# Scores in pairs of adjacent PSUM banks, one matmul per image sum, and full 128-column second row tiles in a two-layer vision transformer tower

### Which function is being tuned?

```python
tokens = einsum('npi,di->npd', patches, W_map) + b_map            # 197 rows with the class token, + positions
mean = jnp.mean(tokens, axis=(-2, -1)); var = jnp.var(tokens, axis=(-2, -1))   # of a whole image
x = (tokens - mean) / sqrt(var + eps) * ln_w + ln_b
q, k, v = per-head projections of x                                # 12 heads of 16
att = softmax(q @ k.T / 4); h = tokens + att @ v                   # tokenizer attention
h = h + (softmax(q2 @ k2.T / 4) @ v2) @ w_proj + b_proj            # second attention, on layernorm(h)
h = h + layernorm(((relu(layernorm(h) @ W1.T + b1)) @ W2.T + b2) @ Wo.T + bo) * gamma + beta
```

### What does the change do?

Scores go to two pairs of adjacent banks, one pair for each row tile, and one exponential reads a pair (two steps, 4 heads). The order in a quad becomes S S M S S M V M. The mean and variance sums of the two images take one matmul each, into unused columns of a maxima bank, and VectorE adds the two row tiles. In the embedding, the values, the projection and the feed-forward output the second row tile has 128 stationary columns instead of 69 (59 of them of no use), and one instruction takes both row tiles of an image out of PSUM. Both `down` jobs now use bank 0, and the second is issued five score steps later.

```diff
-ORDER = ["scores", "maxima", "scores", "maxima", "scores", "scores", "maxima", "values"]
+ORDER = ["scores", "scores", "maxima", "scores", "scores", "maxima", "values", "maxima"]
-RING = [2, 3, 4]
+PAIRS = [(1, 2), (3, 4)]
+MEAN, VAR = 400, 408
+MEAN_STEP, VAR_STEP = 8, 14
...
-        work = [bank(f"work{k}") for k in range(NBANK)]
-        sc_bank = [work[k] for k in RING]
+        sc_bank = [ctx.enter_context(nc.psum_tensor(f"sc_bank{k}", [P, 2, 512], F32)) for k in range(2)]
+        work = [bank("work0")] + [sc_bank[k][:, half, :] for k in range(2) for half in range(2)]
...
-                nc.scalar.copy(down[0:ROWS[0], 2 * b, :], work[k][0:ROWS[0], 0:D])
-                nc.scalar.copy(down[0:ROWS[1], 2 * b + 1, :],
-                               work[k][0:ROWS[1], D:2 * D]).then_inc(read[k], 1)
+                nc.scalar.copy(down[:, 2 * b:2 * b + 2, :].rearrange("p t d -> p (t d)"),
+                               work[k][:, 0:2 * D]).then_inc(read[k], 1)
...
-                    for j in range(4):
-                        hp, T = j // 2, j % 2
-                        step = 4 * q + j
-                        act.wait_ge(sc_full, STEPS * number + step + 1)
+                    for T, R in enumerate(ROWS):
+                        act.wait_ge(sc_full, STEPS * number + 4 * q + 2 * T + 2)
                         nc.scalar.activation(
-                            probs[0:ROWS[T], q % 2, T, 2 * hp:2 * hp + 2, :],
-                            sc_bank[step % len(RING)][0:ROWS[T], 0:2 * S].rearrange("p (h s) -> p h s", h=2),
+                            probs[0:R, q % 2, T, :, :].rearrange("p (k h) s -> p k h s", k=2),
+                            sc_bank[T][0:R, :, 0:2 * S].rearrange("p k (h s) -> p k h s", h=2),
                             ACT.Exp, scale=float(DH) ** -0.5).then_inc(exp_done, 1)
...
-                for T in range(2):
-                    R = ROWS[T]
-                    last = nc.vector.tensor_tensor(dst[0:R, 2 * b + T, :], work[k][0:R, T * D:(T + 1) * D],
-                                                   other(2 * b + T, T, R), ALU.add)
-                last.then_inc(read[k], 1)
+                nc.vector.tensor_tensor(dst[:, 2 * b:2 * b + 2, :],
+                                        work[k][:, 0:2 * D].rearrange("p (t d) -> p t d", t=2),
+                                        other, ALU.add).then_inc(read[k], 1)
...
-                if step < len(RING) and above(rings[step]):
-                    pe.wait_ge(read[RING[step]], rings[step])
-                if above(STEPS * number + step + 1 - len(RING)):
-                    pe.wait_ge(exp_done, STEPS * number + step + 1 - len(RING))
+                if q == 0 and half == 0:
+                    for k, count in rings(T):
+                        if above(count):
+                            pe.wait_ge(read[k], count)
+                pairs = 2 * QUADS * number + 2 * q + T
+                if half == 0 and above(pairs - 1):
+                    pe.wait_ge(exp_done, pairs - 1)
...
-                            last = nc.tensor.matmul(ps[0:ROWS[T], T * D:(T + 1) * D],
-                                                    xT_[half][:, b, COLS[T]], w[half],
+                            last = nc.tensor.matmul(ps[:, T * D:(T + 1) * D],
+                                                    xT_[half][:, whole_tile(b * S, T)], w[half],
...
-                for T in range(2):
-                    last = nc.tensor.matmul(ps[:, 0:IMGS], avg[0:ROWS[T], :], rhs(T),
-                                            start=T == 0, stop=T == 1)
-                last.then_inc(full[k], 1)
+                nc.tensor.matmul(mx_bank[0][:, at:at + 2 * IMGS], avg, rhs, start=True, stop=True).then_inc(done, 1)
...
-                        rows_times(B, "down", [hid], [down_w[:]])
+                    if B.c3 and step in (1, 6):
+                        rows_times(B, "down", [hid], [down_w[:]], (step // 4,))
```

More of the change, by code:

```diff
@@ L47 @@
 COLS = [slice(0, P), slice(P, S)]
+PAD = 2 * P - S
 NT = 2 * IMGS
@@ L70 @@
 NCONST = _at
-JOBS = [("down_0", "c3", 0), ("down_1", "c3", 1), ("ot1_0", "c1", 0), ("ot1_1", "c1", 1),
+JOBS = [("down_0", "c3", 0), ("down_1", "c3", 0), ("ot1_0", "c1", 0), ("ot1_1", "c1", 1),
         ("mt2", "c2", 2), ("ot1_2", "c1", 0),
[2 rows of a table removed]
[2 rows of a table added]
         ("ot2_0", "c2", 0), ("ot2_1", "c2", 1), ("mt1", "a", 2), ("ot2_2", "c2", 0),
[4 rows of a table removed]
-ORDER = ["scores", "maxima", "scores", "maxima", "scores", "scores", "maxima", "values"]
[4 rows of a table added]
+ORDER = ["scores", "scores", "maxima", "scores", "scores", "maxima", "values", "maxima"]
 AHEAD = QUADS
@@ L129, in last, with rings @@
         return k, self.before[k]
-    def rings(self, s):
+    def rings(self, s, pair):
         stop = [other for other, _, _ in JOBS].index(f"ot{s + 1}_0")
-        return [self.before[bank] + sum(self.has(unit) for _, unit, k in JOBS[:stop] if k == bank)
-                for bank in RING]
+        return [(bank, self.before[bank] + sum(self.has(unit) for _, unit, k in JOBS[:stop] if k == bank))
+                for bank in PAIRS[pair]]
     def after(self, times=1):
@@ L214, in vit_tower @@
         xw = xl = sb("xw_xl", [P, NT, D])
-        xT = [[sb(f"xT{s}{k}", [P, IMGS, S]) for k in "AB"] for s in (1, 2)]
-        aT = [sb(f"aT{k}", [P, IMGS, S]) for k in "AB"]
-        fT = [sb(f"fT{k}", [P, IMGS, S]) for k in "AB"]
+        xT = [[sb(f"xT{s}{k}", [P, W + PAD]) for k in "AB"] for s in (1, 2)]
+        aT = [sb(f"aT{k}", [P, W + PAD]) for k in "AB"]
+        fT = [sb(f"fT{k}", [P, W]) for k in "AB"]
         parts = [sb(f"parts{s}", [P, 3, PARTS, W], BF16) for s in (1, 2)]
@@ L541, in values @@
                     act.wait_ge(full[k], n)
-                    for T in range(2):
-                        R = ROWS[T]
-                        last = nc.scalar.copy(
-                            val[s][0:R, 2 * b + T, :, 0:DH],
-                            work[k][0:R, T * D:(T + 1) * D].rearrange("p (h d) -> p h d", h=HEADS))
-                    last.then_inc(read[k], 1)
+                    nc.scalar.copy(
+                        val[s][:, 2 * b:2 * b + 2, :, 0:DH].rearrange("p t h d -> p (t h) d"),
+                        work[k][:, 0:2 * D].rearrange("p (h d) -> p h d", d=DH)).then_inc(read[k], 1)
             def row_norm(k, src, dst, ready, u, done):
@@ L560, in evacuate, with beside_1, beside_2 @@
                     act.wait_ge(full[k], n)
-                    nc.scalar.copy(dst[half][0:rows, :, :].rearrange("p b s -> p (b s)"),
-                                   work[k][0:rows, 0:W]).then_inc(read[k], 1)
+                    nc.scalar.copy(dst[half][0:rows, 0:W], work[k][0:rows, 0:W]).then_inc(read[k], 1)
             def body(B):
                 i = B.i
[L567 to L572, removed]
+                def beside_1(pair):
+                    if B.c3 and pair in (1, 3):
+                        ffn_output(B, pair // 2)
+                def beside_2(pair):
+                    if B.c1 and pair == 1:
                         high_parts(B, 1, i, (2,))
@@ L592, in body @@
                 elif B.c1:
-                    beside_2(2)
+                    beside_2(1)
                 if B.a:
@@ L625, in _ @@
                 nc.vector.memset(val[s][:, :, :, DH:2 * DH], 1.0)
+            for t in (xT[0][0], xT[1][0], aT[0], hid):
+                nc.vector.memset(t[:, W:], 0.0)
+            nc.vector.memset(xin_flat[:, IMGS * CH * S:], 0.0)
             for t in (xT[0][1], xT[1][1], aT[1], fT[1]):
-                nc.vector.memset(t[DB:P, :, :], 0.0)
-            for t in (mv_img, *mv, tok_next, att, h2, down, yn, maxes):
+                nc.vector.memset(t[:], 0.0)
+            for t in (mv_img, dev_img, *mv, tok_next, att, h2, down, yn, maxes):
                 nc.vector.memset(t[:], 0.0)
@@ L636, in _ @@
             for t in (xT[0][1], xT[1][1], aT[1], fT[1]):
-                last = nc.vector.memset(t[DB:DB + 1, :, :], 1.0)
+                last = nc.vector.memset(t[DB:DB + 1, 0:W], 1.0)
             last.then_inc(zeroed, 1)
@@ L728, in embedded_images @@
                 i = B.i
[L729 to L739, removed]
+                if step == MEAN_STEP:
+                    dve.wait_ge(mean_full, i + 3)
+                    nc.vector.tensor_reduce(mean_img[:], mx_bank[0][:, MEAN:MEAN + 2 * IMGS].rearrange("p (t b) -> p b t", t=2),
+                                            AX.X, ALU.add).then_inc(mean_read, 1)
+                    dve.wait_ge(mean_read, i + 3)
+                    for T, R in enumerate(ROWS):
+                        nc.vector.tensor_tensor(dev_img[0:R, T, :], mv_img[0:R, T, :, 0], mean_img[0:R, :],
+                                                ALU.subtract).then_inc(dev_done, 1)
+                if step == MEAN_STEP + 1:
+                    dve.wait_ge(dev_done, 2 * (i + 3))
                     nc.vector.tensor_tensor(sq_img[:], dev_img[:], dev_img[:], ALU.mult).then_inc(sq_done, 1)
```

(84 more changed lines are left out.)

36 lines of the change are left out of this document (18 added, 18 removed), and 12 rows, old and new, of the table JOBS.

### What did one profiled run look like?

One profiled execution on the slowest core, in us unless ns is written; L12 is line 12 of the kernel. 1 busy time (PEld: TensorE's weight loads), 2 busy tenths in 40 slices (PEclk: granted clock), 3 DMA queues, 4 the chain that ended last, 5 costly groups with the idle time before them and its releaser, 6 DMA issues.

```text
span 4160.2 us, 118697 instructions
## 1 busy us (share of the span) xinstructions
PE 3979.1 (96%) x37256; PEld 2933.9 (71%) x37256; DVE 2844.3 (68%) x8798; ACT 2490.4 (60%) x6081; POOL 2117.6 (51%) x2759
## 2 busy tenths in 40 slices
PE   6999999999999999999999999999999999999986
PEld 4677777777777777777777777777777777777763
DVE  3676676677676776776776776776766766766762
ACT  1466666666666566566566666666666666666654
POOL 3454554554554555555555555555555555555532
PEclk8999999999999999999999999999999999999997
DMA  3445445545545545545544544554554554454431
GB/s 100 85 78 90 84 74 90 86 72 90 88 71 89 83 79 87 81 82 85 82 83 82 83 85 79 83 87 79 81 89 80 79 88 83 77 89 84 75 53 27
DMA packets 384896, 337.45 MB, mean 81 GB/s; under 512 B 51792, under 2 KB 376528, under 8 KB 376528
## 3 DMA queue, kind: packets, MB, share of 16 engines
q1 hardware_dynamic: 384848, 336.83, 49.3%
HBM read 81.23 MB, written 19.37 MB: 24 GB/s over the span
## 4 chain that ended last, share of the span: by engine, by line
PE 70%; DVE 9%; ACT 9%; issue 7%; POOL 3%; SPq 1%; DVEq 0%; DMA 0%; ACTq 0%; POOLq 0%
PE work L1030 12%; PE av_bank L944 11%; PE work L929 9%; PE mx_bank L893 9%; PE work L988 8%; PE work L999 7%; PE work L955 5%; ACT probs L511 3%; PE work L975 3%; DVE maxes L653 3%; PE work L1132 2%; PE work L1010 2%; ACT xn L553 2%; POOL rstd L400 2%; DVE bst L709 1%
## 5 line engine op out<-in xcount | busy, mean ns | idle before, releaser
L653 DVE TENSOR_REDUCE maxes<-mx_bank 128x2 f32<-128x394 f32 (+1 forms) x3072 | 1635.6, 559 | 653.2 <-PE mx_bank L893 640.2
L511 ACT ACTIVATE probs<-work 128x394 f32<-128x394 f32 (+1 forms) x3072 | 1333.8, 499 | 436.7 <-PE work L929 427.2
L893 PE MATMUL mx_bank<-stack_k,stack_q 96*128 96x197 bf16 (+1 forms) x6144 | 1020.8, 253 | 48.3 <-DVE maxes L653 19.7
L929 PE MATMUL work<-stack_q,stack_k 99*128 99x197 bf16 (+1 forms) x6144 | 959.8, 252 | 24.9 <-ACT probs L511 19.4
L383 POOL TENSOR_TENSOR parts<-rest,ones 128x394 bf16<-128x394 f32 x384 | 323.5, 842 | 967.8 <-DVE rest L696 967.8
L893 PEld LDWEIGHTS mx_bank<-stack_k,stack_q 96*128 96x128 bf16 (+1 forms) x6144 | 545.0, 107 | 303.6 <-DVE maxes L653 162.1
L929 PEld LDWEIGHTS work<-stack_q,stack_k 99*128 99x128 bf16 (+1 forms) x6144 | 524.6, 105 | 273.7 <-ACT probs L511 183.6
L944 PE MATMUL av_bank<-probs,val 128*32 128x197 f32 x12288 | 660.9, 336 | 9.6 <-ACT probs L511 1.3
L1030 PE MATMUL work<-const,xin 128*128 128x192 f32 (+1 forms) x3072 | 543.8, 327 | 0.7 <-DVE down_b L643 0.7
L1030 PEld LDWEIGHTS work<-const,xin 128*128 128x128 f32 (+1 forms) x3072 | 455.7, 166 | 27.8 <-DVE down_b L643 1.2
L944 PEld LDWEIGHTS av_bank<-probs,val 128*32 128x32 f32 x12288 | 321.8, 109 | 201.9 <-ACT probs L511 70.4
(11 more groups left out here) (120 smaller groups left out, 5879.0 us busy)
## 6 DMA issues: line engine op xcount, KB each, us to landing
xin<-x_dram SPq DMA_DIRECT2D x64, 1182.0 KB, 5.2
stack_q<-parts SPq DMA_DIRECT2D x768, 98.5 KB, 3.6
stack_k<-parts SPq DMA_DIRECT2D x768, 98.5 KB, 5.0
stack_q<-parts SPq DMA_DIRECT2D x768, 49.2 KB, 4.4
stack_k<-parts SPq DMA_DIRECT2D x768, 49.2 KB, 2.4
out_dram<-res SPq DMA_DIRECT2D x64, 192.0 KB
out_dram<-res SPq DMA_DIRECT2D x64, 103.5 KB
const<-const_dram SPq DMA_DIRECT2D x1, 3683.0 KB, 11.7
```

Source lines behind the costliest of these rows:

```text
L511: nc.scalar.activation(probs[0:ROWS[T], q % 2, T, 2 * hp:2 * hp + 2, :], sc_bank[step % len(RING)][0:ROWS[T], 0:2 * S].rearrange("p (h s) ...
L653: nc.vector.tensor_reduce(maxes[0:ROWS[T], 2 * b + T, h:h + 2], mx_bank[step % 2][0:ROWS[T], 0:2 * S].rearrange("p (h s) -> p h s", h=2), ...
L893: last = nc.tensor.matmul(mx_bank[step % 2][0:ROWS[T], h * S:(h + 1) * S], part(stack_q[s], KS, h0 + h, b, COLS[T]), part(stack_k[s], KS, ...
L929: last = nc.tensor.matmul(sc_bank[step % len(RING)][0:ROWS[T], h * S:(h + 1) * S], part(stack_k[s], KM, h0 + h, b, COLS[T]), part(stack_q[ ...
```

### What were the times without the change?

| what | value |
|---|---|
| time, median of 3 runs | 4164.66 us (4164.46 to 4165.16) |
| profiled execution: its time, its span | 4162.02 us, 4160.2 us |
| TensorE matmuls busy | 3979.1 us (96%) |
| VectorE, ScalarE, GpSimd busy | 2844.3 (68%), 2490.4 (60%), 2117.6 (51%) |
| mean granted TensorE clock | 0.987 |
| maxima on VectorE (L653), 3072 | 1635.6 us, 559 ns each |
| exponentials on ScalarE (L511), 3072 | 1333.8 us, 499 ns each |
| embedding matmuls (L1030), 128 and 69 stationary columns | 327 ns each, in both forms |
| TensorE idle before maxima, waiting for VectorE | 19.7 us |
| TensorE idle before scores, waiting for ScalarE | 19.4 us |

### What happened to the run time?

Change in run time: -0.34%.

The changed kernel took 4150.1 us (median of 6 runs, 4148.8 to 4151.51) against 4164.56 us: 0.9966 of the time before, 95% interval 0.9955 to 0.9978. It is faster by 14.5 us where 63 us were forecast.

A forecast was written before the change was run, and what follows sets the result against it. The prediction took TensorE, its matmuls busy 96% of the span, to bound the kernel. From 4165 us it took 83 us (scores' ring) and 25 us (image sums), added 45 us (late last maxima): 4102 us, range 4040 to 4160 us.

The forecast's parts named there:

- The second of two adjacent scores: In each quad, the second score step waits some 0.13 us for a bank; pairs should remove this, gaining 83 us.
- Merged instructions: Merged evacuations and exponentials relieve only ScalarE and VectorE, which have room, so they add nothing to the forecast gain.
- An image sum: Two sums a body, each 0.39 us, take half with one matmul instead of two, gaining 25 us.
- The late last maxima: At each core's end, maxima behind the values make TensorE wait some 0.35 us for the split, costing 45 us.
- The start of the first core: There `down_1` waits for `down_0` in the same bank; taken as even, with no term in the sum.
- The wider second tiles: Add nothing on TensorE, since an embedding matmul takes 327 ns with either number of stationary columns.
- The strongest way to the other side: Maxima bursts put VectorE behind, costing TensorE 0.2 us in each of twelve quads, 154 us, ending near 4256 us; slower 0.15.

### Why was the prediction wrong?

The direction was right and the time lay in the range, but the gain was a quarter of the forecast. **The main cause of the small outcome is that TensorE waits for VectorE to read the row maxima out of their two banks, and to split them behind the last one.** The change removes such waits in the plain quads and meets others around the image sums and at the end of each core. The number: with VectorE's reductions shortened from 561 to 355 ns the same change is worth 70.0 us (4114.36 to 4044.32 us), with full reductions 14.5 us.

A quad is four score steps with three maxima steps and one values block among them; a plain quad has no other work between. In each core one maxima step of 0.172 us moved from the start to the end, 22 us in all; "net" below leaves this move out.

- *The second of two adjacent scores waits for a bank of the ring of three; with pairs the wait goes: 83 us.* The size was right for a plain quad (2.27 to 2.12 us), the cause only in part. With the pairs and the old order the quads stayed at 2.263 to 2.273 us, as before. The gap was set by the third maxima step, which had to wait until VectorE had reduced the first; the scores' own wait lay within it. The new order, which sets the maxima further apart, took it away. The old trace showed it: a reduction ended at 2033.44 and the maxima step followed at 2033.50. With shortened reductions, the old kernel's quads fell only to 2.206 us, so a wait of about 0.09 us for the ring did lie below. That a plain quad gained what was forecast is thus in part luck.
- *Merged instructions relieve ScalarE and VectorE, which have room.* This is the step that failed: room in VectorE on average was taken to mean that TensorE does not wait for it. VectorE is busy 70% of the span, but a maxima bank is often asked for before it is read. In the first quad of a core, without values, two maxima steps are now neighbours, and the image sum between them waits although VectorE was idle before; behind it VectorE is late, as it has maxima, the mean's steps and a 0.61 us subtraction to do. 108 us were forecast for the quads and sums; starts and quads gave 70 us net. Nearly all of the missing 38 us lies in the second core from its start to the third values block: two plain-quad gains and two sums should have given 0.26 + 0.39 = 0.65 us a body, and net it was 0.07 us. With short reductions this stretch gave 63 us more.
- *An image sum (for the mean or the variance of an image) takes half: 25 us.* A sum now costs 0.24 us instead of 0.39 us, 2 x 64 x 0.15 = 19 us. The mean's sum, however, stands behind a maxima bank that VectorE has not read, and TensorE waits about 0.29 us there in each body, 64 x 0.29 = 19 us. With sums, wide tiles and merged evacuations alone, without pairs, merged exponentials and new order, the kernel took 4166.7 us, 1.001 of before (1.0 to 1.002).
- *The late last maxima cost 45 us at the core ends, all of it waiting for the split.* The size held (+44.8 us net), its make-up in part. A wait for VectorE's split of 0.27 us a core, where 0.35 us were forecast, makes 35 us of it. The rest is the values blocks, now parted by a maxima step: net they stand 0.23 us further apart in the first core, and 0.08 us closer in the second, where the kernel before already had a gap. Undoing it brought little: with the last maxima put back before the values the kernel took 4139.4 us, only 11 us less, with intervals that overlap, as TensorE then waited 0.40 us for VectorE ahead of them.
- *The start of the first core is even.* It gave 6 us net.
- *The wider second tiles add nothing.* Right for the embedding (327 to 330 ns), wrong for the values of the tokenizer, where a matmul has only 64 or 128 moving columns: +9.7 us with the transposes behind them. The timeline of TensorE there, before and then after (start, us, line, stationary and moving sizes):

```profile
2010.46 0.28 PE L1010 MATMUL work<-const,xT1B 128*69 128x64 f32 x2
2010.57 0.44 PE L1010 MATMUL work<-const,xT1A 128*128 128x128 f32 x2
```

```profile
2010.56 0.33 PE L1024 MATMUL sc_bank<-const,xT1B 128*128 128x64 f32 x2
2010.73 0.44 PE L1024 MATMUL sc_bank<-const,xT1A 128*128 128x128 f32 x2
```

  With 64 moving columns and 69 stationary ones the next matmul came after 0.11 us, with 128 stationary ones after 0.17 us.
- *The strongest way to the other side: maxima in bursts of three and 0.2 us of waiting in every quad, 4256 us.* The waiting is real, and it is what ate most of the gain, but it comes only where maxima steps are neighbours or VectorE has other work too; plain quads show none.

In sum: 63 us forecast, less 38 us of quads and sums, less 9 us of wide tiles and the rest, leaves the trace's 16 us.

The Trainium skill, on the page "Perfetto Trace Analysis" under "Optimization Strategy", says of a gap that repeats on the engine that should be saturated that it can mean too little PSUM for the next tile. The trace agrees: the 0.13 to 0.15 us gap recurred in each plain quad and ended when one of two maxima banks had been read. The Trainium skill, on the page "TensorE: Matmul & The Clock Gate" under "Weight-path perf modes — Fast Weight Load (FWL) and DoubleRow", says that the fast weight load is on with 128 weights and a type other than FP32. The loads of the embedding and of the scores and maxima fit it: f32 loads grew from 141 ns at 69 columns to 192 ns at 128 in the embedding, while bf16 loads of 128 columns (98 to 102 ns) were shorter than those of 69 (112 to 113 ns). No run here shows that this is the reason; bf16 loads of 36 columns took 97 to 99 ns too.

### What carries over to other kernels?

When a dense engine shows a repeating gap, name the instruction that ends it: list what each of the neighbouring matmuls waits for and see whose finish stands a few hundredths of a microsecond ahead of its start. Two waits can hide in one gap, and removing the one in front (here the scores' ring) moves the gap instead of closing it. An engine at 70% can still pace the kernel where its work comes in bursts or a buffer is asked for soon after it was filled, so cost an added wait by what that engine does in the same microseconds; making the suspected engine quicker in both kernels then shows how much of a change it withholds.

### What did the runs show of the hardware?

- Waits that the profile does not count as idle were worth more here than those it does. TensorE's idle time before maxima, waiting for VectorE, was 19.7 us in the kernel before, yet shortening the reductions there gained 49 us (4163.31 to 4114.36 us). Its plain quads, where no idle time is listed, fell from 2.27 to 2.21 us.
- An exponential over two adjacent banks (788 columns) took 821 ns against 499 ns for one of 394 columns. For the whole kernel that is 1200.9 instead of 1333.8 us of ScalarE's time.
- Halving the columns of a reduction out of PSUM took it from 561 to 355 ns: from these two, about 150 ns of a reduction do not depend on its columns (an estimate: 355 - 206 ns).
